# A twelve-stage decoder: another split of the sort, weights loaded at the start, the TensorE loop of the local layers written out

### What does this kernel compute?

```python
z = x - jnp.max(x, axis=-1, keepdims=True)        # x: scores, 4 x 512 rows of 512
step = (jnp.sum(z, axis=-1, keepdims=True) - 1.0) / n
sorted_z = -jnp.sort(-z, axis=-1)
cumsum_z = jnp.cumsum(sorted_z, axis=-1)
is_gt = sorted_z > step
k = jnp.max(rng * is_gt, axis=-1, keepdims=True)
tau = (cumsum_z - 1.0 - step * k) / k
weights = jnp.clip(z - tau, 0.0)                  # or softmax, by the mean of |x|
```

```python
for i in range(DEPTH):                            # DEPTH = 6, 16 heads of 64, window 32
    x = attn_layer(shift_tokens(x), Wqkv[i], q_scale[i], k_scale[i], Wo[i]) + x
    x = ffn_layer(shift_tokens(x), ln_g[i], ln_b[i], W1[i], b1[i], W2[i], b2[i]) + x
```

### Which lines change?

Four things are changed at once. The sort goes in a group of three batches (12 tiles), whose short runs are sorted batch by batch, and a group of one (4 tiles). The row-wide operations behind the sort that GpSimd did are on VectorE, two of them as one instruction with three operands, which takes in the shift by the maximum and the scaling of the softmax; GpSimd keeps operations of a few columns. The first block and the loads of nine stages move into the block of the sort, into buffers that live until their stage is over. The TensorE loop over the batches of the local layers is written out; the loops of the other engines stay.

```diff
+def place_early(nc, g, stack, io):
+    def place(stage, name, shape, source, dtype=F32):
+        sbuf = room(nc, homes[EARLY.index(stage) + 1])
+        g.early[stage, name] = buffer = sbuf(f"early_{stage}_{name}", shape, dtype)
+        copies.setdefault(stage, []).append((buffer[:, :] if len(shape) == 2 else buffer[:, :, :], source))
...
@@ context_attention_0 (and eight others alike)
-        w = {n: sbuf(f"w_{n}", [P, D]) for n in ("q", "k", "v", "o")}
+        w = {n: g.early["context_0", n] for n in "qkvo"}
-        load(nc, g, [(w[n][:, :], io[f"L0_xattn_w_{n}"]) for n in w] +
-             [(keep[:, :], io["mask_BxS2_if1"].rearrange("b s -> (b s)").unsqueeze(0))],
-             ones=(rows[:, :, :],), zeros=(key_bias[:, :, :],))
+        load(nc, g, [], ones=(rows[:, :, :],), zeros=(key_bias[:, :, :],))
...
@@ fixed_experts_1
-        load(nc, g, [(w_in[:, :], io["L1_ffn_attn_w"]), (w_next[:, :], io["L1_ffn_next_w"]),
-                     (columns[:, :], io["L1_ffn_columns"])])
...
@@ sorted_attention
-    GROUP = 2
-    NG, GT = B // GROUP, GROUP * QT
+    GROUPS = ((0, B - 1), (B - 1, 1))
...
+            @block.sync
+            def _(sp):
+                sp.dma_start(w["q"][:, :], io["L0_attn_Wq"]).then_inc(s["weights_loaded"], 16)
+                sp.dma_start(g.xT[:, 0:S], io["xT"][:, 0:S]).then_inc(s["xT_loaded0"], 16)
+                sp.dma_start(w["k"][:, :], io["L0_attn_Wk"]).then_inc(s["weights_loaded"], 16)
+                sp.dma_start(w["v"][:, :], io["L0_attn_Wv"]).then_inc(s["weights_loaded"], 16)
+                sp.dma_start(g.ident[:, :], io["c_ident"]).then_inc(s["weights_loaded"], 16)
...
+                sp.dma_start(g.x[:, :, :], io["x"].rearrange("b (t p) d -> p (b t) d", p=P)).then_inc(s["x_loaded"], 16)
+                sp.dma_start(g.ctxT[:, :], io["ctxT"]).then_inc(g.early_loaded, 16)
+                for dst, source in copies:
+                    sp.dma_start(dst, source).then_inc(g.early_loaded, 16)
...
-                    for t in range(GT):
-                        nc.gpsimd.tensor_scalar(ranked[:, t, :], ranked[:, t, :], threshold[:, t:t + 1], None,
-                                                ALU.is_gt).then_inc(s["above_done"], 1)
...
+                        nc.vector.tensor_scalar(ranked(m), ranked(m), threshold[:, m:m + 1], None,
+                                                ALU.is_gt).then_inc(s["above_done"], 1)
...
+                        nc.vector.scalar_tensor_tensor(sums(m), scores[:, m, :], minus_max[:, m:m + 1], sums(m),
+                                                       ALU.add, ALU.subtract).then_inc(s["diff_done"], 1)
...
+                        nc.vector.scalar_tensor_tensor(sums(m), soft(m), soft_scale[:, m:m + 1], sums(m),
+                                                       ALU.mult, ALU.add).then_inc(s["weights_done"], 1)
...
+                sort(0, {(4, 1, B - 2): find_flag, (32, 1, 0): store_flag})
+                sort(1, {(8, 1, 0): lambda: scans(0), (16, 4, 0): lambda: scans(1), (16, 1, 0): lambda: above(0),
+                         (32, 8, 0): lambda: scans(2), (32, 4, 0): lambda: above(1), (32, 1, 0): lambda: above(2),
+                         (64, 1, 0): first_counts, (128, 16, 0): first_sums, (128, 1, 0): lambda: subtract_tau(0),
+                         (256, 256, 0): lambda: subtract_tau(1), (256, 128, 0): lambda: subtract_tau(2),
+                         (256, 64, 0): lambda: add_soft(0), (256, 16, 0): lambda: add_soft(1),
+                         (256, 4, 0): lambda: add_soft(2)})
...
@@ local_attention_layers_3, TensorE
                 batch(0, None)
-                with nc.Fori(1, BATCHES, engines=(mybir.EngineType.PE,), hint_back_edge=True,
-                             head_slot={mybir.EngineType.PE: 130}) as k:
+                for k in range(1, BATCHES):
                     batch(k, k - 1)
```

More of the change, by code:

```diff
@@ L125, in open_chip @@
     return g
[L128 to L180, removed]
@@ L850, in load @@
         with nc.Block() as block:
[L851 to L855, removed]
+            if copies:
+                @block.sync
+                def _(sp):
+                    for dst, src in copies:
+                        sp.dma_start(dst, src).then_inc(s["loaded"], 16)
+                    sp.wait_ge(s["loaded"], 16 * len(copies))
             @block.vector
@@ L908, in causal_attention_1 @@
         out = sbuf("heads_out", [P, NT, D])
-        load(nc, g, [(w[n][:, :], io[f"L1_attn_{n}_proj_weight"]) for n in w], ones=(rows[:, :, :],))
+        load(nc, g, [], ones=(rows[:, :, :],))
         project(nc, g, [Projection(w["q"], False, q_parts), Projection(w["k"], False, k_parts)],
@@ L1030, in differential_attention_2 @@
         out = [sbuf(f"heads_out{i}", [P, NT, D]) for i in range(2)]
[L1031 to L1034, removed]
+        gamma, beta, lamb = (g.early["differential", n] for n in ("gamma", "beta", "lamb"))
+        load(nc, g, [], ones=(rows[:, :, :],))
         project(nc, g, [Projection(w[n], False, parts[n]) for n in parts], Values(w["v"], False, rows))
@@ L1105, in context_attention_2, with _ @@
         out = sbuf("heads_out", [P, NT, D])
-        b_q, b_k = sbuf("b_q", [P, 1]), sbuf("b_k", [P, 1])
-        b_v, b_o = sbuf("b_v", [1, D]), sbuf("b_o", [1, D])
+        b_q, b_k, b_v, b_o = (g.early["context_2", f"b_{n}"] for n in "qkvo")
         keep = [sbuf(f"keep{i}", [n, T], I32) for i, (_, n) in enumerate(KT_CTX)]
         mask = [sbuf(f"mask{i}", [P, T], BF16) for i in range(len(KT_CTX))]
[L1110 to L1114, removed]
+        fetched = signals(nc, stack, "keep_loaded", "filled")
+        with nc.Block() as block:
+            @block.sync
+            def _(sp):
+                for i, (k0, kn) in enumerate(KT_CTX):
+                    sp.dma_start(keep[i][:, :], io["mask_turned"][k0:k0 + kn, :]).then_inc(fetched["keep_loaded"], 16)
+            @block.vector
+            def _(dve):
+                nc.vector.memset(rows[:, :, :], 1.0).then_inc(fetched["filled"], 1)
+                nc.vector.memset(mask[1][:, :], 0.0).then_inc(fetched["filled"], 1)
+        project(nc, g, [Projection(w["q"], False, q_parts, b_q), Projection(w["k"], True, k_parts, b_k)],
+                Values(w["v"], True, rows, b_v))
         with ExitStack() as inner:
@@ L1769, in sparse_or_soft_attention_0, with merging_steps @@
         y = sbuf("attended", [P, NT, D])
-        load(nc, g, [(w[n][:, :], io[f"L0_attn_W{n}"]) for n in w])
-        sorted_attention(nc, g, w, y)
+        sorted_attention(nc, g, io, copies, w, y)
         finish(nc, g, "tokens", y)
-def merging_steps():
-    run = 1
-    while run < S:
+def merging_steps(first, last):
+    run = first
+    while run <= last:
         apart = run
@@ L1783, in merging_steps, with sort_order, sorted_attention @@
         run *= 2
-def sorted_attention(nc, g, w, y):
-    GROUP = 2
-    NG, GT = B // GROUP, GROUP * QT
-    RUNS = [1 << i for i in range(S.bit_length() - 1)]
-    STEPS = len(list(merging_steps()))
-    NC = len(RUNS) - 1
+def sort_order(first, count):
+    done = 0
+    for b in range(first, first + count):
+        for done, (run, apart) in enumerate(merging_steps(1, 4)):
+            yield run, apart, done, (b - first) * QT, QT
+    for run, apart in merging_steps(8, S // 2):
+        done += 1
+        yield run, apart, done, 0, count * QT
+def sorted_attention(nc, g, io, copies, w, y):
+    GROUPS = ((0, B - 1), (B - 1, 1))
+    LAST = len(GROUPS) - 1
+    SHORT, LONG = (2, 4), tuple(1 << i for i in range(3, S.bit_length() - 1))
+    ORDERS = [list(sort_order(*group)) for group in GROUPS]
     with ExitStack() as stack:
@@ new lines, in tiles_of, with of_batch, ranked, sums @@
+        def tiles_of(n):
+            first, count = GROUPS[n]
+            return range(first * QT, (first + count) * QT)
+        def of_batch(b):
+            return slice(b * QT, (b + 1) * QT)
+        def ranked(m):
+            n = 0 if m < GROUPS[1][0] * QT else 1
+            return turns[n][0][:, m - GROUPS[n][0] * QT, :]
+        def sums(m):
+            n = 0 if m < GROUPS[1][0] * QT else 1
+            return turns[n][1][:, m - GROUPS[n][0] * QT, :]
+        def soft(m):
+            return ranked(m) if m < GROUPS[1][0] * QT else turns[0][0][:, m - GROUPS[1][0] * QT, :]
@@ new lines, in compared_by, with ends_before @@
+        def compared_by(n, run, first_tile):
+            before = sum(len(order) for order in ORDERS[:n])
+            at = next(i for i, (r, apart, _, t, _) in enumerate(ORDERS[n]) if (r, apart, t) == (run, run, first_tile))
+            return 2 * (before + at + 1)
+        def ends_before(n, run, part):
+            per_group = [len(SHORT) * count + len(LONG) for _, count in GROUPS]
+            if run in SHORT:
+                return sum(per_group[:n]) + part * len(SHORT) + SHORT.index(run)
+            return sum(per_group[:n]) + len(SHORT) * GROUPS[n][1] + LONG.index(run)
@@ L1962, in clip, with copy_ends @@
-                def clip(n):
```

(147 more changed lines are left out.)

435 lines of the change are left out of this document (206 added, 229 removed).

### What does the profiler show before the change?

The page is one execution under the profiler, slowest core; times in us unless marked ns, Lnnn a source line. Parts: engine busy times, 40 slices in busy tenths (PEclk is TensorE's granted clock), DMA queues, the critical chain, the costliest instruction groups (busy, mean ns, idle before and its releaser), DMA issues. The chain is left out here.

```text
span 5393.1 us, 131203 instructions
## 1 busy us (share of the span) xinstructions
PE 4122.7 (76%) x45549; PEld 2416.3 (45%) x45678; DVE 3272.7 (61%) x5912; ACT 2679.9 (50%) x5510; POOL 1336.2 (25%) x2908
## 2 busy tenths in 40 slices
PE   2003767876669896786994679999999999999997
PEld 1002333433332221443441337666666667666765
DVE  7994444544447676435555337676766666666665
ACT  2124623544447575441222436565666566566664
POOL 0062200111101111110000234444444444343443
PEclk7556977988779898887995779999999999999998
DMA  1000020000000000003440000000000000000000
GB/s 33 0 0 3 2 63 28 1 4 1 10 27 1 1 1 1 13 6 101 135 132 4 3 23 28 5 10 23 5 27 5 9 23 5 10 23 6 27 5 11
DMA packets 60379, 110.36 MB, mean 20 GB/s; under 512 B 11351, under 2 KB 43203, under 8 KB 58604
## 3 DMA queue, kind: packets, MB, share of 16 engines
q1 hardware_dynamic: 59126, 101.70, 6.6%
q0 software_dynamic: 784, 1.80, 0.2%
HBM read 96.06 MB, written 1.74 MB: 18 GB/s over the span
## 5 line engine op out<-in xcount | busy, mean ns | idle before, releaser
L673 DVE TENSOR_REDUCE minus_max<-banks 128x1 f32<-128x512 f32 (+4 forms) x1152 | 606.1, 570 | 323.0 <-PE banks L568 316.1
L638 ACT ACTIVATE probs<-banks 128x512 f32<-128x512 f32 (+4 forms) x1152 | 581.0, 556 | 342.0 <-PE banks L606 339.6
L2768 POOL TENSOR_TENSOR loc_cos_part<-loc_cos_part,loc_sin_part 128x512 f32<-128x512 f32 x388 | 494.5, 1275 | 756.3 <-DVE loc_sin_part L3198 756.3
L2841 PE MATMUL banks<-loc_w_qkv,loc_shifted 128*128 (+1 forms) x1552 | 420.0, 417 | 90.9 <-issue 75.9
L2841 PEld LDWEIGHTS banks<-loc_w_qkv,loc_shifted 128*128 128x128 f32 x1552 | 298.3, 202 | 138.9 <-issue 78.3
L606 PE MATMUL banks<-q_stack,k_stack 64*128 64x512 bf16 (+3 forms) x1152 | 255.4, 383 | 101.0 <-DMA q_stack<-max_rows 73.1
L3195 DVE TENSOR_TENSOR loc_cos_part<-banks,loc_table 128x512 f32<-128x512 f32 x388 | 264.6, 682 | 87.1 <-ACT loc_square L3063 86.6
L3231 DVE TENSOR_TENSOR loc_headsT<-banks,loc_sum_inv 128x512 f32<-128x512 f32 x192 | 132.6, 690 | 300.4 <-ACT loc_sum_inv L3103 289.8
L3223 DVE TENSOR_REDUCE loc_minus_max<-banks 128x4 f32<-128x384 f32 x386 | 197.0, 552 | 177.1 <-PE banks L2908 176.4
L697 POOL CAST max_parts<-minus_max 128x8 bf16<-128x8 f32 x192 | 36.7, 191 | 1053.9 <-DVE minus_max L673 1053.9
L3063 ACT ACTIVATE loc_square<-banks 128x512 f32<-128x512 f32 x388 | 226.6, 590 | 142.7 <-PE banks L2841 142.7
(11 more groups left out here) (512 smaller groups left out, 9518.8 us busy)
## 6 DMA issues: line engine op xcount, KB each, us to landing
expert_share<-limited_rows SPq DMA_DIRECT2D x136, 256.0 KB, 4.0
expert_w<-in_L_ffn_pairs_dram SPq DMA_DIRECT2D x84, 192.0 KB, 2.4
loc_w_qkv<-in_L_ffn_Wqkv_dram SPq DMA_DIRECT2D x7, 1536.0 KB, 8.2
expert_share<-grouped_rows SPq DMA_DIRECT2D x32, 256.0 KB, 4.1
q_stack<-max_rows SPq DMA_DIRECT2D x384, 3.0 KB
loc_v_edge<-loc_v SPq DMA_DIRECT2D x192, 32.0 KB, 1.8
fixed_w<-in_L_ffn_experts_dram SPq DMA_DIRECT2D x8, 514.5 KB, 3.7
loc_pack<-in_L_ffn_pack_dram SPq DMA_DIRECT2D x6, 537.5 KB, 4.2
```

Source lines behind the costliest of these rows:

```text
L638: nc.scalar.activation(probs[(a % 2) * C + k][e][0:kn, q0:S], t_bank[e][0:kn, q0:S], ACT.Exp, scale=scale).then_inc(s["exp_done"], 1)
L673: nc.vector.tensor_reduce(minus_max[:, u, e, qs[0]:qs[0] + len(qs)], view, AX.X, ALU.max, negate=True).then_inc(s["max_done"], 1)
L2768: nc.gpsimd.tensor_tensor(cos_part[:, tiles, :], cos_part[:, tiles, :], sin_part[:, tiles, :], ALU.add).then_inc(s["summed"], 1)
L2841: ins = nc.tensor.matmul(g.bank[3 * j][:, (t % 2) * QK:(t % 2 + 1) * QK], xs[:, t * P:(t + 1) * P], w_qkv[:, ds(at, QK)], start=True, stop ...
```

### How long did it take before?

| what | value |
|---|---|
| time, median of 3 | 5388.47 us |
| profiled execution: time, span | 5394.93 us, 5393.1 us |
| busy: TensorE, VectorE, ScalarE, GpSimd | 4122.7, 3272.7, 2679.9, 1336.2 us |
| mean granted TensorE clock | 0.871 |
| 3288 to 5331 us (local layers): TensorE, VectorE, ScalarE, GpSimd busy | 1923.94, 1417.33, 1247.06, 832.35 of 2043 us |
| granted clock, 3376.5 to 3380.5 us (behind a turn of the loop) | 0.50 |
| granted clock, 3479.6 to 3481.6 us (in mid-batch) | 1.00 |
| 240 to 440 us (second sort): VectorE, ScalarE, GpSimd busy | 191.00, 67.97, 97.22 of 200 us |
| first VectorE operation of the next block behind the sort | 481.65 us |
| instruction fetch queues (q8, q14) | 6.01 and 0.84 MB |

### What was predicted before the run?

The prediction took TensorE to bound the local layers and VectorE the sort. From 5388 us it took 100 (local layers), 26 (sort) and 32 (loads), giving 5230 us, 8 times in 10 between 5190 and 5285.

### What happened to the run time?

Run time went down by 3.2%.

The changed kernel takes 5219.23 us (median of 4 runs, 5218.02 to 5223.76), the kernel before 5391.3 us on the same chips. The ratio is 0.9683, 95% interval 0.9667 to 0.970: 172 us less. The profiled execution spans 5218.4 us against 5393.1 us.

A forecast was written before the change was run, and what follows sets the result against it.

The forecast's parts named there:

- The local layers: Last 2100 us: writing out TensorE's loop over batches removes up to 115 us of idle and slow work; 100 counted.
- the deduction: Local layers: 100 us counted of up to 115, since other engines catch up in the pause and their turns may show.
- The price of a turn: TensorE's loop in the local layers: 23 turns idle 3.3 us each, 75.9 us, plus about 1.5 us slow work per turn.
- The start of the sort: First comparison starts near 16 us instead of 42.75, with one batch's slice of xT first; minus 24 with 2 given back.
- Under the sort: VectorE's passes under the last sort: about 28 us more, less some 8 of slowing, plus 3 for more, smaller comparisons.
- the flag's sum: Start of the sort: 2 us given back for this sum, within the minus 24 us.
- the relief of VectorE's comparisons: Under the last sort: some 8 us of slowing goes, against 3 us more for more and smaller comparisons.
- The tail: Behind the sort: eight tiles become four, and GpSimd's 12.35 us comparison becomes about 3 us on VectorE; minus 25 us.
- The sort in all: Whole sort, bounded by VectorE: minus 24, minus 25, plus 20 and plus 3 give about minus 26 us.
- The loads: Nine loads between stages leave their waits, the first holding TensorE 8.18 us, about 2 of it transfer; together minus 32 us.
- The strongest case against: Written-out code reaches TensorE slower, or every straight stretch stalls: 5 us more per batch, about 5450 us; slower kernel 0.03.

### Why was the prediction right in its size, and where its steps were off?

The main cause of the gain is the end of the turns of TensorE's loop in the local layers. With that loop written out and nothing else changed the kernel took 5280 us where it had taken 5392, and the local layers lost 112.3 us; all four edits together took them down by 113.3. A turn of the loop costs a wait for a block of instructions: in all 76 turns of four kernels with such a loop one 16 KB block moved 2.9 to 3.6 us ahead of the body's first matmul.

- **The local layers, forecast 100 us, measured 113.3.** The two parts were sized right: 75.9 us of idle time and 35 to 45 us of slow work behind it (37.9 measured in the three groups of matmuls that follow a turn, 40.0 in TensorE's busy time of the stage). The step that failed is the deduction, that the other engines would catch up in the pause and show turns of their own. Nothing of the kind came: TensorE's wait for VectorE's z, the likeliest place, was 31.6 us before and 31.8 after. At 69% busy before, VectorE had the room. What did come were four waits of TensorE for instructions in the written-out code, 3.3 us in all.
- **The price of a turn, forecast 3.3 us in 23 turns.** The sum was right, but it is no constant of a turn. It is 22 turns back of 3.43 us and an entry of 0.46 us. With the same body and the same 22 turns but the loop's head at slot 64 of its 16 KB block instead of 130, a turn cost 1.43 us and the kernel 5316 us; at slot 0 it cost 2.35 us and the kernel 5349 us. The block of instructions moves 3.1 to 3.2 us on average ahead of the first matmul in each of them, and only the time by which it leads the end of the body changes. With two batches in the body 10 turns cost 1.46 us each and 97 of the 112 us were had.
- **The start of the sort, forecast at 16 us, measured at 25.20.** The term was mis-sized by 9 us. What ends the wait of the first matmul isn't the slice of xT but the identity, the last issued of the five transfers that it waits for: issued at 2.60 us, it landed at about 14.2. Over the first 16 us the transfer engines were 90% busy, 61% with the patterns from GpSimd's queue and 29% with all the rest. That these delay it is argued, not tried; the early loads don't, as with them put back in their stages it landed at 14.0. Then the eight matmuls of the first scores took 5.80 us, the first of them 1.06 us each and the last 0.59; in the two kernels made from the changed one they took 3.80 us, so about 2 of the 9 us come and go from kernel to kernel.
- **Under the sort, forecast +25 us with the flag's sum, measured +16.2.** VectorE's row operations grew by 26.1 us (13.7 of scans, 5.0 of thresholds, 8.2 of subtractions, 8.2 of additions, less 9.0 of scans before), close to the forecast of 28, and the flag's sum (of |x|, by which the branch is picked) took 2.3 where 2 were put. The mis-sized term is the relief of VectorE's comparisons, forecast at 8 us less 3 for more and smaller ones: all comparisons together fell from 367.3 to 351.5 us, by 15.8. Before, the second sort's took 18.3 us longer than the first's for the same work, with GpSimd busy for 91 of 204 us beside them. All of that lies where GpSimd worked: the 43 comparisons beside a GpSimd instruction took 18.1 us longer than their likes in the first sort, the 47 others 0.1. About 16 us lie beside the subtraction and the addition with two whole rows as inputs and 2 us beside the comparison with the threshold. With this last one alone put back on GpSimd, VectorE lost 4.1 us to 12 tiles. The other two were not put back, so their share is read from the trace of before and not tried. Against the relief stood three waits for ScalarE's copies in the short runs, 5.7 us, not in the sum.
- **The tail, forecast -25 us, measured -26.8**, from half the tiles and the threshold's comparison, 12.35 us on GpSimd for eight tiles before and 1.68 on VectorE for four now.
- **The sort in all, forecast -26, measured -28.2:** that the sums agree is luck. A start 9 us later than forecast and a stretch under the sort 9 us shorter than forecast cancelled. The stage itself holds only to about 4 us: with the sort untouched it took 491.1 to 495.5 us in five kernels.
- **The loads, forecast -32, measured -34.0;** with only the loads put back in their stages, those grew by 34.7 us, and the kernel took 5247.7 us, 28 more. It is seen at the first: TensorE's gap ahead of it fell from 8.18 to 5.64 us, the rest of the gap being block edges and fills.

The strongest case against, that written-out code would reach TensorE more slowly than the loop's body, didn't come true: no wait for issue of the first projection above 0.22 us is left in 24 batches, and fewer blocks are fetched (328 in place of 367 on the main instruction queue). The four new waits of up to 1 us in other lines are all that is left of it.

### What carries over to other kernels?

Here a loop on the engine that bounds the stage paid at each turn what its next instructions took to arrive, less the lead of that fetch, and then often paid again in slow matmuls. Look for waits for issue on the first line of the body, multiply by the turns, and read the duration of what follows against the same line in mid-body. Writing the loop out ended both, but for 3.5 us of new waits; two batches per turn gave 97 of the stage's 112 us and a better slot for the loop's head 76 of 112, without any change to the work. And waits of one stage whose weights don't depend on the one before are worth taking out, but here only at 1 to 8 us a stage. And before work is shared between VectorE and GpSimd, compare the same instruction with and without the other engine beside it: GpSimd's operations with two whole rows as inputs cost about 1 us in each VectorE comparison beside them, the one with a single row 0.3 us in every second one.

### What did the runs show of the hardware?

The place of a loop in its 16 KB instruction blocks moved a whole kernel by 71 us in 5387, with the body's work unchanged. A change of the body's length should move such a price too, as it moves the body's end; of that there is one case only, 1.46 us a turn instead of 3.43 with two batches in the body.

A short pause doesn't always cost TensorE its clock. Behind the 22 turns of before, of 3.1 to 4.0 us, the eight matmuls were slow in all but one; behind the 22 of 1.2 to 1.8 us at slot 64 in three (pauses of 1.73 to 1.82 us). With the head at slot 0 both occur behind pauses of 1.7 to 2.9 us. Eight slow ones take up to 3.78 us, at a granted clock of 0.50, which is 1.2 GHz; eight quick ones take 1.99 us at 1.00, 2.4 GHz. The Trainium skill, "TensorE: Matmul & The Clock Gate", section "HAM oscillation — how this bites in real kernels", describes such a loss behind waits for transfers; here waits for instructions do the same.

GpSimd's comparison of a row with a threshold, 1.5 us a tile with VectorE idle, took 2.2 to 2.6 us beside VectorE comparisons of up to 1024 elements and 4.0 us beside those of up to 2048. VectorE pays as well: in the kernel before, a comparison of 1792 elements took 2.02 us in the first sort and 2.98 beside GpSimd's subtraction of two rows.
